# Second attention's keys and values made in the shared blocks, and the expert results gathered and summed in another order

**Profiler page.** One profiled execution on the slowest core, in us unless ns is written; L12 is line 12 of the kernel. 1 busy time (PEld: TensorE's weight loads), 2 busy tenths in 40 slices (PEclk: granted clock), 3 DMA queues, 4 the chain that ended last, 5 costly groups with the idle time before them and its releaser, 6 DMA issues.

```text
span 1220.2 us, 19401 instructions
## 1 busy us (share of the span) xinstructions
PE 988.7 (81%) x6766; PEld 910.7 (75%) x6767; DVE 734.5 (60%) x1603; ACT 543.5 (45%) x1228; POOL 386.8 (32%) x335
## 2 busy tenths in 40 slices
PE   2769998779997699999999999912665129999993
PEld 2659998669996499999999999912553018898993
DVE  5679885579886554343333343356565847886771
ACT  2648774558775523244443444310543004444440
POOL 3530000530001306733123433076311033555442
PEclk9869999979999799999999999956797559999997
DMA  9600000010000202223233331032015022545521
GB/s 336 227 1 1 1 1 2 1 48 2 1 2 21 79 1 79 75 100 136 77 108 112 112 107 42 31 117 63 1 56 189 0 105 88 114 117 144 148 32 21
DMA packets 44838, 88.39 MB, mean 72 GB/s; under 512 B 7074, under 2 KB 37922, under 8 KB 42466
## 3 DMA queue, kind: packets, MB, share of 16 engines
q0 software_dynamic: 10896, 36.84, 10.8%
q1 hardware_dynamic: 27682, 43.44, 10.5%
q10 hardware_dynamic: 6192, 7.21, 1.7%
HBM read 56.74 MB, written 30.21 MB: 71 GB/s over the span
## 4 chain that ended last, share of the span: by engine, by line
PE 70%; DVE 13%; POOL 5%; issue 4%; ACT 3%; DMA 3%; ACTq 0%; DVEq 0%; POOLq 0%; SPq 0%
PE psum L1720 40%; PE psum L1993 9%; PE psum L2185 7%; PE psum L1833 4%; PE psum L1981 3%; POOL rms L498 2%; POOL y_got L599 2%; DVE reached L1598 2%; DVE dup L1104 1%; PE psum L1814 1%; PE psum L1851 1%; DVE hot L1649 1%; DVE stat L1049 1%; DMA gate_w<-in_gate 1%; DVE xn L1058 1%
## 5 line engine op out<-in xcount | busy, mean ns | idle before, releaser
L1426 DVE TENSOR_TENSOR hT_l<-psum,hT_h 128x384 fp32r<-128x384 f32 x108 | 55.3, 553 | 121.6 <-ACT hT_h L663 121.6
L1720 PE MATMUL psum<-w_h,xbT_h 128*128 128x320 f32 (+1 forms) x304 | 101.4, 333 | 0.9 <-issue 0.9
L530 POOL TENSOR_TENSOR oT_l<-oT,oT_h 128x256 fp32r<-128x256 f32 x32 | 23.3, 727 | 244.8 <-ACT oT_h L663 244.8
L1421 DVE TENSOR_TENSOR hid<-psum,silu 128x384 f32<-128x384 f32 x108 | 55.7, 524 | 74.2 <-PE psum L1720 59.1
L1720 PE MATMUL psum<-w_l,xbT_h 128*128 128x320 f32 (+1 forms) x304 | 98.6, 324 | 0.0
L1720 PE MATMUL psum<-w_h,xbT_l 128*128 128x320 f32 (+1 forms) x304 | 97.9, 322 | 0.0
L1993 PE MATMUL psum<-w_h,hT_h 128*128 128x256 f32 x324 | 93.5, 289 | 1.6 <-DVE hT_l L1426 1.6
L1993 PE MATMUL psum<-w_l,hT_h 128*128 128x256 f32 x324 | 91.1, 281 | 0.0
L1993 PE MATMUL psum<-w_h,hT_l 128*128 128x256 f32 x324 | 90.3, 279 | 0.0
L1233 DVE TENSOR_TENSOR pT_l<-psum,pT_h 128x512 fp32r<-128x512 f32 x128 | 84.6, 681 | 7.2 <-ACT pT_h L663 6.9
L654 POOL DMA_INDIRECT y<-ye,tokens x32 | 57.5, 1796 | 86.9 <-DVE ye L1707 79.6
(11 more groups left out here) (383 smaller groups left out, 3154.6 us busy)
## 6 DMA issues: line engine op xcount, KB each, us to landing
w_raw<-in_experts POOLq DMA_DIRECT2D x8, 2176.0 KB, 8.7
v_raw<-in_experts SPq DMA_DIRECT2D x8, 2048.0 KB, 8.3
expert_rows<-zeros SPq DMA_DIRECT2D x1, 6144.0 KB, 22.2
expert_results<-zeros SPq DMA_DIRECT2D x1, 6144.0 KB, 39.9
xb<-expert_rows SPq DMA_DIRECT2D x39, 128.0 KB, 2.0
expert_results<-y_sb ACTq DMA_DIRECT2D x38, 128.0 KB, 1.7
x<-in_x SPq DMA_DIRECT2D x4, 512.0 KB, 8.1
y<-x POOLq DMA_DIRECT2D x1, 2048.0 KB, 16.4
```

The lines of the kernel that those rows point to most:

```text
L1421: dve.tensor_tensor(hid[:, lo:hi], psum[:, 2 * c + 1, 0:hi - lo], silu[:, lo:hi], ALU.mult).then_inc(s["h_s"], 1)
L1426: dve.tensor_tensor(hT_l[:, 3 * c:3 * c + 3, :], psum[:, 5 + c, 0:3 * P].rearrange("p (k c) -> p k c", k=3), hT_h[:, 3 * c:3 * c + 3, :].b ...
L1720: last = pe.matmul(o, l, r, start=n == 0, stop=n == len(pairs) - 1)
```

**Old kernel.**

| what | value |
|---|---|
| time, median of 3 | 1216.05 us (1215.43 to 1218.97) |
| profiled execution | 1221.8 us, span 1220.2 us |
| TensorE matmul busy | 988.7 us, 81% |
| VectorE busy | 734.5 us, 60% |
| ScalarE busy | 543.5 us, 45% |
| GpSimd busy | 386.8 us, 32% |
| mean granted TensorE clock | 0.907 of full |
| TensorE busy in 570-600 / 800-820 / 820-840 us | 29.69 of 30 / 6.02 of 20 / 1.48 of 20 us |
| granted clock there | 1.00 / 0.50 / 0.50 |

**Reference program.**

```
x = x + attention0(ctx, layernorm(x), mask)
# stage two: one shared feed-forward, and 8 experts of which each token takes the best two
shared = ffn(xf, shared weights)              # ffn = silu(x Wg^T) * (x Wu^T) @ Wd^T, 256 -> 704 -> 256
topw, topi = top_k(softmax(xf @ gate_w.T), 2); topw = topw / topw.sum(-1)
x = x + shared + sum over the two chosen experts of topw * expert(xf)
# stage three: each token attends to 64 context rows of its batch element, 4 heads
x = x + softmax((ln(x) Wq^T)(ctx Wk^T)^T / 8) (ctx Wv^T) Wo^T + bo
# stage four: 8 experts, each of which chooses 512 tokens
x = x + experts1(ln(x))
```

**Modification.**

1. The loads of the second attention's weights, and all that makes `kb`, `vb`, `sc` and `vo`, move into the shared blocks 5 to 14 (`context_step(n)` on TensorE, VectorE and ScalarE, through PSUM bank 4). The bias `bo1` is added into `vo` for one head instead of to the rows by GpSimd.
2. Of a token's two slots, the lower one (always an earlier expert's) goes to index 0. The 16 gathers of lower results start when the blocks ahead of the last expert are stored; 16 gathers of higher results follow the last block.
3. Tiles 0 to 7 are summed ahead of the attention's loop, tiles 8 to 15 inside its first eight rounds. The second attention's normalization moves from VectorE to ScalarE, with a shift made on GpSimd.
4. The last chunk of the hidden rows has 64 real rows of 128; its free half now holds a copy of those 64, of which the low part is taken, so the third matmul of that chunk's down product is left out (17 matmuls a block instead of 18). VectorE multiplies and subtracts 64 columns or rows more, in operations of their own.

```diff
@@ GpSimd
+            done = pool.value_load(table[0:1, 0, E:E + 1], min_val=LEAST * (E - 1), max_val=ROUTED)
+            pool.wait_ge(s["yst"], 1 + done * 16)
+            for t in range(TILES):
+                gather_results(y_low[:, t, :], 0, t, "got_low")
             blocks_done(pool)
             for t in range(TILES):
...
+                if t >= 4:
+                    pool.wait_ge(s["out0"], t - 3)
+                gather_results(y_got[:, t % 4, :], 1, t, f"got{t % 4}")
                 if t % GT == GT - 1 and t > GT:
                     inverse_group(2, t // GT - 1, 1.0, LN_EPS)
+                    shift_group(2, t // GT - 1, SHIFTS1 + t // GT - 1)
...
-            for t in range(TILES):
-                pool.tensor_tensor(x[:, t, :], x[:, t, :], bo1[:], ALU.add).then_inc(s["x1b"], 1)
@@ ScalarE
+            def normalized2(t):
+                act.wait_ge(s["sh_s"], 2 * (SHIFTS1 + t // GT + 1))
+                act.activation(xn[:, t, :], x[:, t, :], ACT.Identity, bias=shift[:, t:t + 1],
+                               scale=rstd[:, t:t + 1]).then_inc(s["xa_s"], 1)
+            for t in range(GT):
+                normalized2(t)
...
                 attention_high(t)
+                if t + GT < TILES:
+                    normalized2(t + GT)
                 if t + 3 < TILES:
                     tokens_high(t + 3)
@@ VectorE
+                step(dve.tensor_tensor(slot[0][:], slot_f[0][:], slot_f[1][:], ALU.min))
+                step(dve.tensor_tensor(slot[1][:], slot_f[0][:], slot_f[1][:], ALU.max))
...
+                    if c:
+                        dve.tensor_tensor(hid[:, F:], psum[:, 3, FB - HALF:FB], silu[:, F - HALF:F], ALU.mult)
...
+            def combine_low(t):
+                step(dve.scalar_tensor_tensor(out=x[:, t, :], in0=y_low[:, t, :], scalar=weight[0][:, t:t + 1],
+                                              in1=x[:, t, :], op0=ALU.mult, op1=ALU.add))
+            def combine_high(t):
+                dve.wait_ge(s[f"got{t % 4}"], 16 * (t // 4 + 1))
+                dve.scalar_tensor_tensor(out=x[:, t, :], in0=y_got[:, t % 4, :], scalar=weight[1][:, t:t + 1],
+                                         in1=x[:, t, :], op0=ALU.mult, op1=ALU.add).then_inc(s["out0"], 1)
+            def summed(t):
+                combine_high(t)
+                if t % GT == GT - 1:
+                    dve.wait_ge(s["out0"], t + 1)
+                    statistics(2, t // GT, x)
             blocks_done(dve)
+            dve.wait_ge(s["got_low"], TILES * 16)
+            for t in range(2 * GT):
+                combine_low(t)
+            for t in range(2 * GT):
+                summed(t)
...
                 if t + 3 < TILES:
                     tokens_low(t + 3)
+                if t < 2 * GT:
+                    combine_low(2 * GT + t)
+                    summed(2 * GT + t)
             added1(TILES - 1)
@@ TensorE
                     for k in range(3 * c, 3 * c + 3):
+                        pairs = [(hT_h, wh), (hT_h, wl)] + ([(hT_l, wh)] if k < FT - 1 else [])
+                        for m, (a, w) in enumerate(pairs):
...
+            def context_step(n):
+                if n == 7:
...
+                    for k in range(KX):
+                        last = pe.transpose(psum[0:PX, 4, k * P:(k + 1) * P], xc1[:, k * PX:(k + 1) * PX], ident[:])
+                elif n == 8:
+                    pe.wait_ge(s["a1_l"], 1)
+                    pe.wait_ge(s["c1_dve"], 1)
+                    for which in range(2):
+                        for k in range(KC):
...
+                            last = products(psum[:, 4, which * D + k * P:which * D + (k + 1) * P],
+                                            [(w[:, which, c, cols], a[:, c, :]) for c in range(KX)
+                                             for w, a in ((c_h, cT_h), (c_h, cT_l), (c_l, cT_h))])
+                elif n in (11, 12):
...
+                    for m in range(KC):
+                        last = products(psum[:, 4, m * D:(m + 1) * D],
+                                        [(w[:, 0, k, cols], a[:, b, k, :]) for k in range(KC)
+                                         for w, a in ((a_h, kb_h), (a_h, kb_l), (a_l, kb_h))])
+                elif n in (13, 14):
...
+                    for k in range(KC):
+                        last = products(psum[:, 4, k * D:(k + 1) * D],
+                                        [(a[:, b, k, :], w[:, 1, k, :]) for a, w in ((vb_h, a_h), (vb_h, a_l), (vb_l, a_h))])
...
+                context_step(n)
                 hidden_transposed(n)
```

More of the change, by code:

```diff
@@ L41 @@
 RMS_EPS = 1e-8
-RT_PADDED, RT_SHIFTED, RT_PICKED, RT_STEPS = 1, 3, 18, 58
+RT_PADDED, RT_SHIFTED, RT_PICKED, RT_SLOTS, RT_STEPS = 1, 3, 18, 55, 68
 NORM1_DVE = 2 * GT
+SHIFTS1 = GROUPS - NORM1_DVE // GT
 R1_GATES, R1_FLAGS, R1_CHOSEN = 12, 54, 56
@@ L54 @@
 FT = 6
+HALF = F - (FT - 1) * P
 FW = 2 * KC * F + FT * D
@@ L208, in build @@
         slot = [sb(f"slot{i}", [P, TILES], U32, cmb) for i in range(2)]
+        early = ExitStack()
+        c_raw = sb("c_raw", [PX, 2, KX, D], F32, early)
+        c_h = sb("c_h", [PX, 2, KX, D], F32R, early)
+        early.close()
+        a_l = sb("a_l", [P, 2, KC, D], F32R, early)
+        vo_sum = sb("vo_sum", [P, B, D], F32, early)
+        early.close()
         y_got = sb("y_got", [P, 8, D], F32, cmb)
@@ L211, in build @@
         w_h = [sb(f"w_h{i}", [P, FW], F32R, moe) for i in range(2)]
+        c_l = sb("c_l", [PX, 2, KX, D], F32R, early)
+        a_raw = sb("a_raw", [P, 2, KC, D], F32, early)
+        early.close()
         logitT = sb("logitT", [E, T], F32, moe)
@@ L215, in build @@
         rsum = sb("rsum", [P, TILES], F32, moe)
-        slot_f = sb("slot_f", [P, TILES], F32, moe)
+        slot_f = [sb(f"slot_f{i}", [P, TILES], F32, moe) for i in range(2)]
+        lower = [sb(f"lower{i}", [P, TILES], F32, moe) for i in range(2)]
+        share = [sb(f"share{i}", [P, TILES], F32, moe) for i in range(2)]
+        vb_h = sb("vb_h", [P, B, KC, P], F32R, early)
+        vb_l = sb("vb_l", [P, B, KC, P], F32R, early)
+        sb("second_half", [P, T // 2], F32, early)
+        a_h = sb("a_h", [P, 2, KC, D], F32R, early)
+        early.close()
         xT_h = sb("xT_h", [P, KC, T], F32R, moe)
@@ L222, in build @@
         w_l = [sb(f"w_l{i}", [P, FW], F32R, moe) for i in range(2)]
+        kb_h = sb("kb_h", [P, B, KC, H * C], F32R, early)
+        sb("second_half_l", [P, T // 2], F32, early)
+        kb_l = sb("kb_l", [P, B, KC, H * C], F32R, early)
+        early.close()
+        y_low = sb("y_low", [P, TILES, D], F32, early)
+        early.close()
         xT_l = sb("xT_l", [P, KC, T], F32R, moe)
@@ L244, in build @@
         favour = sb("favour", [P, TILES, E], F32, moe)
+        sc_h = sb("sc_h", [P, B, KC, H * C], F32R, moe)
+        sc_l = sb("sc_l", [P, B, KC, H * C], F32R, moe)
+        vo_h = sb("vo_h", [P, B, KC, D], F32R, moe)
+        vo_l = sb("vo_l", [P, B, KC, D], F32R, moe)
+        bo1 = sb("bo1", [P, D], F32, moe)
         moe.close()
+        xc1 = y_sb[:, 0:DC]
+        cT_h, cT_l = xbT_h[0:PX], xbT_l[0:PX]
         at1 = ExitStack()
[L249 to L266, removed]
         x1_h = sb("x1_h", [P, GT, KC, P], F32R, at1)
@@ L416, in _ @@
             sp.dma_start(w_raw[:, FGU:], ap["experts0"][0][:, FGU:]).then_inc(s["shared_in"], 16)
+            sp.dma_start(xc1, ap["ctx"]).then_inc(s["a1_in"], 16)
+            sp.dma_start(c_raw[:], ap["wkv1"]).then_inc(s["a1_in"], 16)
+            sp.dma_start(bo1[0:C], ap["bo1"].partition_broadcast(C)).then_inc(s["a1_in"], 16)
+            sp.wait_ge(s["lg_t"], 1)
+            sp.dma_start(a_raw[:], ap["wqo1"]).then_inc(s["a1_in"], 16)
             def load_block(m):
@@ L542, in _, with shift_group @@
                                pattern=[[1, P]], channel_multiplier=-1).then_inc(s["cst"], 1)
+            def shift_group(n, g, before):
+                tiles = slice(g * GT, (g + 1) * GT)
+                pool.tensor_scalar(shift[:, tiles], mean_var[:, tiles, 0], -1.0, None, ALU.mult).then_inc(s["sh_s"], 1)
+                pool.wait_ge(s["sh_s"], 2 * before + 1)
+                pool.wait_ge(s["rstd_s"], n * GROUPS + g + 1)
+                pool.tensor_tensor(shift[:, tiles], shift[:, tiles], rstd[:, tiles], ALU.mult).then_inc(s["sh_s"], 1)
             for g in range(GROUPS):
@@ L545, in _ @@
                 if g * GT >= NORM1_DVE:
[L546 to L550, removed]
+                    shift_group(1, g, g - NORM1_DVE // GT)
             def load_weights(w):
@@ L592, in _, with gather_results @@
             split_weights(E, 0)
+            def gather_results(o, k, t, name):
+                pool.indirect_dma_start(out=o, out_offset=None, in_=results[0:ROUTED * P],
+                                        in_offset=bass.IndirectOffsetOnAxis(ap=slot[k][:, t:t + 1], axis=0),
+                                        bounds_check=ROUTED * P - 1, oob_is_err=False).then_inc(s[name], 16)
```

(220 more changed lines are left out.)

15 lines of the change are left out of this document (4 added, 11 removed).

**After the run.** Change in run time: -2.3%.

| what | before | after |
|---|---|---|
| time, median of 4 runs each | 1217.51 us (1215.43 to 1221.2) | 1190.65 us (1186.13 to 1191.09) |
| ratio | | 0.9766, 95% interval 0.9748 to 0.9784 |
| span of the profiled execution | 1220.2 us | 1188.7 us |

The kernel is faster by 26.9 us on the medians. The two profiled spans differ by 31.5 us, but part of that is scatter: the stretch ahead of the blocks, whose code the change leaves alone, ended 2.5 us earlier in the one than in the other.

A forecast was written before the change was run, and what follows sets the result against it. Gathers were taken as the limit where the change acts most, TensorE in the shared blocks; -39 + 8 + 9 - 6 = -28 us gave 1188 us, 1177 to 1201 in 8 of 10 cases.

The forecast's parts named there:

- the four terms: Whole kernel: -39 until the scores start, +8 in the loop, +9 in the shared blocks, -6 for the matmul; sum -28 us.
- 39 us less until the scores start: Between last block and attention loop: only eight gathers come ahead, so scores start near 813.5 instead of 852.8 us.
- the 1.41: Gathers behind the last block: GpSimd issues them at 1.41 us each, so eight take until 807.8 us.
- The landing of 2.89 us: Behind the eighth gather: 2.89 us of landing, then a sum of 0.49 and four statistics of 0.41 us, to about 812.8.
- 8 us given back by the loop: Second attention's loop: two groups of statistics cost 3.3 us, engine hand-overs for tiles 8 and 12 some 2 us each.
- The two sums a tile: Loop's first eight rounds: two sums each, 0.98 us, nearly fit VectorE's idle 1.18 us before each maximum.
- a clock kept at half: Loop: with GpSimd hand-overs and 4 us TensorE waits per context step, about 1222 us; slower given 0.03.
- 9 us more in the shared blocks, 5.7 of products and 3 of waits: Shared blocks, bound by TensorE: moved products cost 5.7 us, and VectorE's in-order clears and small subtractions 3 us of waits.
- the price of the 24 products of 128 columns: Shared blocks: moved products, 36 of 256 columns and 24 of 128, priced from 0.118 us for 256 columns, 5.7 us together.
- 6.4 us less by the matmul left out: Down products of 54 blocks: one matmul fewer saves 0.118 us in each, 6.4 us.

**Why the prediction came out near, and which terms were off.**

The main cause of the gain is that 24 of the 32 gathers left the stretch between the last block and the second attention's loop. Behind the last block GpSimd issues gathers one after the other at 1.3 us, and the next stage's scores wait for those that come ahead of the loop. With all 32 put back there, and the moved constants and the shorter down product kept, the kernel took 1216.74 us, as before the change within its interval (ratio 0.9987, 0.9970 to 1.0004). With only the gathers of each token's lower slot made early it took 1197.30; with only the second half of the tiles moved into the loop 1202.67; with both 1190.65.

The prediction said 1188 us, 28 us less, and 1190.65 was measured, 26.9 us less. That the sum came so near is in part luck: one saving was 2 us larger than priced and another 2 us smaller, one cost was 2 us smaller, and in the traces the four terms come to 30.5 us less. Term by term:

- *39 us less until the scores start*, from eight gathers at 1.41 us, then the eighth one's landing, sum and statistics. It was 41.0 us in the traces (57.36 to 16.35 us behind the last result). That the gathers set this start holds: eight gathers more cost 10.3 us, 1.29 each, and 16 more 21.1 us, 1.32 each. The pitch was 1.30 us in a row: the 1.41 had normalization steps and one gather of 2.33 us in it. The landing of 2.89 us, added behind a gather's end, counts from its start. And the path behind the eighth gather was another: the scores need only the first four tiles, whose statistics were ready at 805.94 us, but GpSimd makes their inverse and shift only when it has issued all eight (807.26 to 809.26 us), and ScalarE's `xn` follow. The eighth gather's own sum and statistics ended just ahead of the chain: VectorE then still waited 0.28 us for ScalarE. From the end of the eighth gather to the scores it is 5.0 us on this path, where the prediction had 5.7 on the other; that is luck.
- *8 us given back by the loop*, from statistics and hand-overs between engines: 7.9 us against before. The two sums a tile nearly fit into VectorE's wait ahead of its maxima, as argued (that wait fell from 18.9 to 13.3 us). What costs is the hand-over after the last sum of a group, here in the chain after, at tile 11:

```profile
830.32 0.99 PE psum L1800 x6
...
832.97 0.33 DVE x_l L1606
...
833.73 0.50 DVE x L1583
834.25 1.42 DVE stat L1094 x4
835.69 0.39 DVE mean_var L1097 x4
...
836.16 0.20 POOL rstd L493
...
836.44 1.05 POOL rstd L495
837.49 0.24 POOL shift L561
...
838.55 0.37 ACT x_h L686
838.94 0.43 DVE x_l L1606
839.42 1.65 PE psum L1800 x6
```

  From the end of the sum at 834.23 us to the next `x_l` it is 4.7 us, VectorE, GpSimd and ScalarE one after the other, and it stands in the chain twice. It stretches the round, from one `x_l` to the next, from 3.03 us to 5.97 and 5.93. The rounds right behind take 4.21 and 4.29 us. There the granted clock has fallen: it was 1.00 from 828 to 836 us, TensorE was busy for only 1.02 us from 836 to 840, and from 840 to 844 the clock was 0.50 (1.2 GHz), so that six score products took 1.65 us instead of 0.99. The prediction put nothing in its sum for that, and named a clock kept at half only among what could go wrong. With no sums in the loop it took 55.0 us, so their whole price is 9.5 us.
- *9 us more in the shared blocks, 5.7 of products and 3 of waits*: the products took 7.1 us and the waits were none, so two misses in part cancel. The step that failed is the price of the 24 products of 128 columns, taken at half of a 256-column one: they took 2.63 us, 0.110 us each, nearly the 0.118 of 256 columns. VectorE's clears and subtractions fitted beside the blocks.
- *6.4 us less by the matmul left out*: mis-sized. Blocks got shorter by 4.5 us in the trace, by 0.12 us in shared ones but by 0.067 us in routed ones. With the matmul put back the time was 1191.77 us, 1.1 us more, within the scatter; with three more left out it fell by 11.4 us, 3.8 us for each instead of 6.4. There TensorE waited 4.9 us in the routed blocks, 1.2 in the changed kernel, for instruction issue and the block's rows. How much of the 1.1 to 5.3 us is the one matmul's own end-to-end worth stays open.

Moving the constants, the largest part of the diff, gained nothing by itself: with all gathers late the scores started 4.7 us sooner than before, and by the steps that left the chain about half of that is the normalization's move to ScalarE; against it stand 7.1 us in blocks that TensorE bounds. The move may be worth having because it clears the way: with the gathers gone from there, the constants could have been the next chain. That is argued, not shown; the kernel with early gathers and late constants wasn't tried.

**What to carry to other kernels.**

Between two stages ask which engine issues one thing after another there, and what of that is already known: results of all experts but the last can be fetched while the last still runs, if they are sorted so that a fixed half of the fetches never needs the last one. Count only what the next stage's first tiles need ahead of it, and put the rest where the next loop's engine waits anyway; then the price is the hand-over between engines at each group, and the clock that TensorE loses by it, not the sums. Work moved under a stage that one engine bounds costs its full time if it is that engine's work: here the moved products cost 7.1 us, more than the 2.5 us that their place had cost.

**What the runs showed of the hardware.**

- A gather's rows land 2.8 us after its start on GpSimd, in the median of the kernel after, and 1.8 us after it has left GpSimd.
- The gathers keep their pitch of 1.30 us (1.00 and 0.30 to the next) beside running routed blocks and their loads, and in the idle stretch alike.
- A product of 128 columns with 96 rows takes 0.110 us in a row of 24, one of 256 columns 0.118 us, at full clock: halving the columns saved almost nothing.
- The unchanged stretch ahead of the blocks ended between 420.60 and 425.53 us in the seven profiled executions, with the same code in it, so that single spans differ by some us.
